# Attentional pairwise interactions on eight cores: one product instruction a step becomes two, one for each unit

## The chip, the cores and the metric

The kernel runs on all 8 cores of one Trainium2 chip; each takes 512 of the 4096 rows of the batch and does the same work on them, with no traffic between cores. The metric is the device time in microseconds of the slowest core.

## The reference, cut to what matters

```python
linear_part = jnp.sum(lin_table[x], axis=1)              # x: 4096 x 40 indices below 100000
embd = V_table[x]                                        # 40 fields of 64 numbers
pw = embd[:, :, None, :] * embd[:, None, :, :]           # every pair of fields
h = jax.nn.relu(jnp.einsum('bijk,ka->bija', pw, W1) + b1)
scores = jnp.einsum('bija,ao->bijo', h, W2) + b2
probs = jax.nn.softmax(scores, axis=2)
weighted_embd = jnp.sum(jnp.sum(probs * pw, axis=2), axis=1)
return jax.nn.sigmoid(linear_part + weighted_embd @ Wf + bf)[:, 0]
```

All in float32.

## The kernel before

A core has 512 rows of the batch: 2 groups (g) of 2 halves of 128. The two halves share the partitions (64 numbers of an embedding each). The 40 fields of a group make 10 blocks of 4 fields; pairs of blocks make the steps, 52 for a group and 104 in all: "cross" (block a with a later block b, 4 x 4 pairs of fields), "near" (pairs within two neighbouring blocks) and "far" (what is left of pairs within blocks). Per group there are 45 crosses, 5 nears and 2 fars. A cross or a near has 4 chunks of 512 columns, and so has the first far; the last far has one. Two chunks make a unit, and a unit is what the PE and ScalarE hand to each other; there are 206.

One step goes like this. VectorE multiplies the embeddings into a ring of 4 buffers, `prod` (function `product`, L449 for a cross, L454 to L456 for a near, L459 for a far), and signals `prod_ready` once for the step. The PE (`hidden`, L327) multiplies each unit with W1 into one of two pairs of PSUM banks and signals `z_done` for the unit. ScalarE (L411) adds the bias and takes the relu into a ring of 4, `hid`, and signals `hid_ready`. The PE (`scores`, L342) multiplies that with W2 one step later. VectorE may write a buffer of the ring once the PE is through with the step that used it 4 steps ago (a wait on `z_done`).

Ahead of it stands the gather: 160 indirect DMAs, each for one field of 128 rows, issued one after the other by POOL (L260) in the order of the fields, 8 for each block of 4 fields and two halves. Beyond the first ones, a gather waits until the one two before it has landed (IN_FLIGHT = 2), and some wait for a step of the PE (ASKED_AT). When the 8 of a block are there, the PE transposes them (`turn_fields`, L279), and ScalarE copies the result to `et` (L376), which VectorE's products read. The place of each such transposition in the PE's order is a table written by hand (TURNS): those of group 1 stand at steps 47, 48, 50, 52, 56, 60, 64, 68, 72 and 76. All engines work strictly in their written order.

Scores of 16 steps at a time are turned by the PE (`turn_scores`, L289) and copied by VectorE into a table (`keep_scores`, L516 to L531). From step 78 on the PE also makes the parts of a Gram matrix (`gram_part`, L313; VectorE scales its input at L478 and copies at L486, ScalarE at L384), then turns dots (L299, copied at L493). The softmax sums of both groups and the end are VectorE's (L543 to L569).

The diff touches `hidden`, where the PE waits for the products, and `product`.

Of the kernel before, what the change touches and what calls it, by code (L numbers as in the profile page):

```python
# [19 lines left out]
ALU = mybir.AluOpType  # L20
# [5 lines left out]
P = 128  # L26
BANK = 512
HALVES = 2
FPC = BANK // P
CORES = 8  # L30
CHUNKS = 4
# [33 lines left out]
def attentional_fm(nc, x_idx, lin_first, lin_last, W1, b1, W2, b2, Wf, bf, sorting, out):  # L65
# [6 lines left out]
    NS = len(STEPS)  # L72
# [6 lines left out]
    with ExitStack() as ctx:  # L79
# [3 lines left out]
        def sem(name):  # L83
            return ctx.enter_context(nc.semaphore(name))
# [48 lines left out]
        prod_ready = sem("prod_ready")  # L133
# [18 lines left out]
        def chunks_in(k):  # L152
            return STEPS[k][2] if STEPS[k][0] == "far" else CHUNKS

        def units_of(k):
            return [up for up in range(2) if 2 * up < chunks_in(k)]
# [3 lines left out]
        def unit(g, k, up):  # L160
            return UNITS.index((g, k, up))

        def units_before(step):

            return len([1 for g, k, _ in UNITS if g * NS + k < step])
# [43 lines left out]
        def et_ready(g, m):  # L209
            return emptied_count(ORDER.index(("et", g, m)))  # L210
# [56 lines left out]
        def _(pe):  # L267
# [49 lines left out]
            def hidden(g, k):  # L317
                for up in units_of(k):
                    u = unit(g, k, up)
                    if u >= ZRING:  # L320
                        pe.wait_ge(hid_ready, u - ZRING + 1)
                    pe.wait_ge(prod_ready, g * NS + k + 1)
                    for h in range(HALVES):
                        half = slice(K * h, K * (h + 1))
                        for xy in range(2):
                            q = min(2 * up + xy, chunks_in(k) - 1)
                            mm = nc.tensor.matmul(ps[K * xy:K * (xy + 1), 2 * (u % ZRING) + h, :], w1[half, :],  # L327
                                                  prod[half, (g * NS + k) % RING, q, :], start=True, stop=True)
                    mm.then_inc(z_done, 1)
# [22 lines left out]
            for s in range(G * NS):  # L352
                hidden(*divmod(s, NS))
                for n in turns_at(s, ("block",)):
                    turn_scores(n)
                for n in turns_at(s, ("et",)):
                    turn_fields(n)
                parts = turns_at(s, ("gram",))
                if parts:
                    gram_part(*parts)  # L360
                for n in turns_at(s, ("dot",)):
                    turn_dots(n)
                if s > 0:
                    scores(*divmod(s - 1, NS))
# [68 lines left out]
        def _(dve):  # L433
            def fields(g, m, n=1):

                return et[:, g, BANK * m:BANK * (m + n)].rearrange("p (m x) -> p m x", m=n)

            def product(s):
                g, k = divmod(s, NS)
                kind, a, b = STEPS[k]  # L440
                newest = {"cross": b, "near": 2 * a + 1, "far": 2 * (a + b) - 1}[kind]
                dve.wait_ge(emptied_act, et_ready(g, newest))
                if s >= RING:
                    dve.wait_ge(z_done, units_before(s - RING + 1))
                to = prod[:, s % RING]
                if kind == "cross":
                    one = et[:, g, BANK * a:BANK * (a + 1)].rearrange("p (i x) -> p i x", i=FPC)
                    other = et[:, g, BANK * b:BANK * (b + 1)].rearrange("p (q x) -> p q x", q=CHUNKS)
                    ins = nc.vector.tensor_tensor(to.rearrange("p q (i x) -> p q i x", i=FPC),  # L449
                                                  one.unsqueeze(1).to_broadcast([P, CHUNKS, FPC, P]),  # L450
                                                  other.unsqueeze(2).to_broadcast([P, CHUNKS, FPC, P]), ALU.mult)
                elif kind == "near":
                    both = fields(g, 2 * a, 2)
                    nc.vector.tensor_tensor(to[:, 0:2], both, both, ALU.mult)  # L454
                    nc.vector.tensor_tensor(to[:, 2:4, 0:BANK - P], both[:, :, 0:BANK - P], both[:, :, P:BANK], ALU.mult)
                    ins = nc.vector.tensor_tensor(to[:, 2:4, BANK - P:BANK], both[:, :, BANK - P:BANK], both[:, :, 0:P], ALU.mult)  # L456
                else:
                    every = fields(g, 2 * a, 2 * b)
                    ins = nc.vector.tensor_tensor(to[:, 0:b].rearrange("p q (m x) -> p (q m) x", m=2), every[:, :, 0:2 * P],  # L459
                                                  every[:, :, 2 * P:4 * P], ALU.mult)  # L460
                ins.then_inc(prod_ready, 1)

            def linear_part(g):
                for m in range(BLOCKS):
# [116 lines left out]
            for s in range(LAST + 1):  # L581
                product(s)
                if s == FIRST[BLOCKS - 1] + 2:
                    linear_part(0)
                if s == NEXT_AT[BLOCKS - 1] + 2:
                    linear_part(1)
                for n in turns_at(s - AHEAD, ("block",)):
                    keep_scores(n)
                for n in turns_at(s - AHEAD, ("gram",)):
                    if not by_act(ORDER[n]):  # L590
                        keep_gram(n)
                for n in turns_at(s - AHEAD, ("dot",)):
                    keep_dots(n)
                n = s - GRAM_AT - 1
                if 0 <= n < len(GRAM_PARTS):
                    scale_part(n)
                if s == NS + 8:
                    soft_start(0, 0)
                if s == NS + 10:
                    soft_start(0, 1)  # L600
                if s == NS + 17:
                    soft_total(0, 0)
                if s == NS + 19:
                    soft_total(0, 1)
# [52 lines left out]
```

## Time and profile before

| what | us |
|---|---|
| median of 3 runs | 480.77 (479.99 to 486.12) |
| the profiled execution, its own time | 484.82 |
| its span, the slowest core (core 2) | 483.2 |
| spans of the eight cores | 472.0 to 483.2 |

The profile is of one execution, taken on the slowest core. Times of its rows are microseconds from the start of the span unless marked ns. Engines: PE is TensorE's matmuls, PEld its loads of weights, DVE is VectorE, ACT is ScalarE, POOL is GpSimd. L449 is line 449 of the kernel. The granted clock is the share of full speed that TensorE was given.

### The profile page before, as it was taken

To read this page: it belongs to the slowest core of one execution; us is meant where nothing else is said; L and a number is where in the kernel's file an instruction comes from. 1 tells how busy PE (TensorE), PEld (TensorE's weight loads), DVE (VectorE), ACT (ScalarE), POOL (GpSimd) and SP (SyncE) were. 2 spreads that over 40 slices of the span, in tenths; PEclk is the share of its full clock that TensorE was granted. 3 is DMA by queue.
4 is the path that set the end of the run, shared out by engine and by line. 5 is a ranking of instruction groups with operands and counts; after the bars stand their busy time and mean duration, and the time that the engine had idled before them with its cause. 6 is when DMAs were issued, how large, how long until landed. Compare 5 with 4: busy or idle time off the path is not lost.

```text
span 483.2 us, 9796 instructions; the slowest of 8 cores (472.0 to 483.2 us)
## 1 busy us (share of the span) xinstructions
PE 374.7 (78%) x3721; PEld 127.0 (26%) x3721; DVE 315.1 (65%) x309; ACT 251.2 (52%) x257; POOL 242.9 (50%) x166
## 2 busy tenths in 40 slices
PE   0055397979999999993887957978999799999600
PEld 0011022222222222230222212222565463444100
DVE  0033257658877878754469719755887768774996
ACT  0132254645777777773455637654564355556502
POOL 5776577678787878867677866773000000000000
PEclk9998788988999999997799879988999899999955
DMA  1111101100000000010110010110000000000000
GB/s 23 25 19 25 19 17 18 19 17 15 18 12 18 15 17 14 14 19 15 19 18 18 12 21 14 18 19 8 3 4 3 3 3 1 1 1 1 1 0 0
DMA packets 6412, 6.14 MB, mean 13 GB/s; under 512 B 3676, under 2 KB 3808, under 8 KB 6368
## 3 DMA queue, kind: packets, MB, share of 16 engines
q0 software_dynamic: 5120, 5.34, 6.3%
q8 instruction: 32, 0.52, 0.5%
q1 hardware_dynamic: 1248, 0.19, 0.2%
q14 instruction: 12, 0.10, 0.1%
HBM read 5.51 MB, written 0.00 MB: 11 GB/s over the span
## 4 chain that ended last, share of the span: by engine, by line
PE 43%; issue 20%; DMA 14%; POOL 14%; DVE 7%; ACT 1%; POOLq 0%; DVEq 0%; ACTq 0%
PE ps L327 22%; POOL raw L260 14%; PE ps L342 11%; DMA raw<-lin_first,idx 8%; DMA raw<-lin_last,idx 6%; PE ps L313 5%; PE ps L299 2%; DVE dot L558 1%; DVE prod L449 1%; PE ps L279 1%; PE ps L289 1%; DVE summed L560 1%; DVE mx L543 1%; DVE total L551 1%; ACT hid L411 0%
## 5 line engine op out<-in xcount | busy, mean ns | idle before, releaser
L411 ACT ACTIVATE hid<-ps,b_col 128x1024 f32<-128x1024 f32 x206 | 220.5, 1117 | 126.6 <-PE ps L327 121.5
L449 DVE TENSOR_TENSOR prod<-et 128x2048 f32<-128x2048 f32 x90 | 203.4, 2286 | 104.1 <-ACT et L376 50.8
L327 PE MATMUL ps<-prod,w 64*64 64x512 f32 x1648 | 211.7, 630 | 9.8 <-DVE prod L449 8.9
L260 POOL DMA_INDIRECT raw<-lin_first,idx x80 | 122.4, 1530 | 51.0 <-issue 21.3
L260 POOL DMA_INDIRECT raw<-lin_last,idx x80 | 119.8, 1497 | 36.2 <-issue 27.3
L342 PE MATMUL ps<-hid,w_slot 128*32 128x512 f32 x824 | 117.9, 639 | 0.4 <-ACT hid L411 0.4
L327 PEld LDWEIGHTS ps<-prod,w 64*64 64x64 f32 x1648 | 56.3, 137 | 164.2 <-issue 162.0
L279 PE MATMUL ps<-ident,raw 128*128 128x128 f32 x80 | 16.4, 341 | 68.0 <-DMA raw<-lin_last,idx 68.0
L279 PEld LDWEIGHTS ps<-ident,raw 128*128 128x128 f32 x80 | 10.8, 171 | 83.5 <-issue 83.5
L342 PEld LDWEIGHTS ps<-hid,w_slot 128*32 128x32 f32 x824 | 16.7, 110 | 57.8 <-issue 55.6
L376 ACT COPY et<-ps 128x512 f32<-128x512 f32 x20 | 11.7, 585 | 35.9 <-PE ps L279 27.8
L313 PEld LDWEIGHTS ps<-scaled,et 64*40 64x40 f32 x1024 | 25.7, 192 | 8.2 <-issue 8.2
L313 PE MATMUL ps<-scaled,et 64*40 64x40 f32 x1024 | 25.2, 258 | 2.8 <-DVE table L525 2.8
L454 DVE TENSOR_TENSOR prod<-et 128x1024 f32<-128x1024 f32 x10 | 12.2, 1220 | 11.0 <-PE ps L327 11.0
L369 PE MATMUL ps<-ident,prob 128*4 128x128 f32 x1 | 0.4, 371 | 24.4 <-ACT prob L430 24.4
L486 DVE COPY raw<-ps 104x480 f32<-104x480 f32 (+1 forms) x11 | 7.1, 642 | 14.1 <-PE ps L313 14.1
L397 ACT ACTIVATE table<-table 128x800 f32<-128x800 f32 (+2 forms) x8 | 6.7, 864 | 16.7 <-DVE table L546 16.7
L493 DVE COPY dot<-ps 128x320 f32<-128x320 f32 x20 | 9.4, 491 | 8.6 <-PE ps L299 8.3
L391 ACT ACTIVATE stage<-ps,b_col 128x512 f32<-128x512 f32 x8 | 5.5, 687 | 18.1 <-PE ps L342 18.1
L478 DVE TENSOR_SCALAR scaled<-et,wf_col 128x960 f32<-128x960 f32 (+1 forms) x11 | 14.1, 1284 | 0.0
L384 ACT COPY raw<-ps 104x480 f32<-104x480 f32 (+1 forms) x11 | 6.0, 547 | 12.0 <-PE ps L313 11.9
L299 PEld LDWEIGHTS ps<-ident,raw 104*128 104x128 f32 x80 | 9.7, 205 | 8.1 <-issue 8.1
(36 smaller groups left out, 115.4 us busy)
## 6 DMA issues: line engine op xcount, KB each, us to landing
raw<-lin_first,idx POOLq DMA_INDIRECT x80, 3.4
raw<-lin_last,idx POOLq DMA_INDIRECT x80, 3.4
idx<-x_idx SPq DMA_DIRECT2D x2, 40.0 KB, 1.8
sorter<-sorting SPq DMA_DIRECT2D x1, 64.0 KB
w<-W SPq DMA_DIRECT2D x1, 32.0 KB
b_col<-b SPq DMA_DIRECT2D x2, 0.5 KB
w_col<-W SPq DMA_DIRECT2D x1, 0.5 KB
wf_col<-Wf SPq DMA_DIRECT2D x1, 0.5 KB
```

The lines of the kernel that those rows point to most:

```text
L260: nc.gpsimd.indirect_dma_start(out=raw[:, g, r // HALVES, ROW * (r % HALVES):ROW * (r % HALVES + 1)], out_offset=None, in_=(lin_first, lin ...
L279: mm = nc.tensor.transpose(ps[:, turn_bank(n), P * j:P * (j + 1)], raw[:, g, FPC * m + j, 1:1 + HALVES * K], ident[:])
L299: mm = nc.tensor.transpose(ps[:, turn_bank(n), P * j:P * j + GP], gram[h][0:GP, FPC * q + j:P * F:F], ident[0:GP, 0:GP])
L313: mm = nc.tensor.matmul(ps[GSTEP * g:GSTEP * g + F, turn_bank((first, second)[h]), F * r:F * (r + 1)], et[half, g, b + r:F * P:P], scaled[ ...
L327: mm = nc.tensor.matmul(ps[K * xy:K * (xy + 1), 2 * (u % ZRING) + h, :], w1[half, :], prod[half, (g * NS + k) % RING, q, :], start=True, s ...
L342: mm = nc.tensor.matmul(ps[32 * c:32 * c + 32, SCORE_BANKS[number % 2], :], w2_slot[:, 32 * t:32 * t + 32], hid[:, u % HRING, BANK * h:BAN ...
L376: nc.scalar.copy(et[:, g, BANK * m:BANK * (m + 1)], ps[:, turn_bank(n), :]).then_inc(emptied_act, 1)
L411: nc.scalar.activation(hid[:, u % HRING, :], z, ACT.Relu, bias=b1_col[:, 0:1]).then_inc(hid_ready, 1)
L449: ins = nc.vector.tensor_tensor(to.rearrange("p q (i x) -> p q i x", i=FPC), one.unsqueeze(1).to_broadcast([P, CHUNKS, FPC, P]), other.uns ...
L454: nc.vector.tensor_tensor(to[:, 0:2], both, both, ALU.mult)
L478: nc.vector.tensor_scalar(scaled[:, n % 2, :, 0:rows, :], et[:].rearrange("p g (f b) -> p g b f", b=P)[:, :, b:b + rows, :], wf_col[:, 0:1 ...
L493: nc.vector.tensor_copy(dot[:, :, h, FPC * q:FPC * (q + 1), :], src).then_inc(emptied_dve, 1)
```

## The change

Each cross step's product, one instruction of 2048 elements for each partition, is made by two of 1024, the first for chunks 0 and 1 (the step's first unit) and the second for chunks 2 and 3; each signals `prod_ready`. A near step keeps its three instructions; the first, which makes unit 0, now has a signal of its own, and the last signals for unit 1. A far step keeps its one instruction, which signals as many units as it has. The PE waits for the unit in place of the step: `prod_ready` now counts units.

```diff
--- before.py
+++ after.py
@@ -319,7 +319,7 @@
                     u = unit(g, k, up)
                     if u >= ZRING:
                         pe.wait_ge(hid_ready, u - ZRING + 1)
-                    pe.wait_ge(prod_ready, g * NS + k + 1)
+                    pe.wait_ge(prod_ready, u + 1)
                     for h in range(HALVES):
                         half = slice(K * h, K * (h + 1))
                         for xy in range(2):
@@ -436,6 +436,7 @@
                 return et[:, g, BANK * m:BANK * (m + n)].rearrange("p (m x) -> p m x", m=n)
 
             def product(s):
+
                 g, k = divmod(s, NS)
                 kind, a, b = STEPS[k]
                 newest = {"cross": b, "near": 2 * a + 1, "far": 2 * (a + b) - 1}[kind]
@@ -446,19 +447,22 @@
                 if kind == "cross":
                     one = et[:, g, BANK * a:BANK * (a + 1)].rearrange("p (i x) -> p i x", i=FPC)
                     other = et[:, g, BANK * b:BANK * (b + 1)].rearrange("p (q x) -> p q x", q=CHUNKS)
-                    ins = nc.vector.tensor_tensor(to.rearrange("p q (i x) -> p q i x", i=FPC),
-                                                  one.unsqueeze(1).to_broadcast([P, CHUNKS, FPC, P]),
-                                                  other.unsqueeze(2).to_broadcast([P, CHUNKS, FPC, P]), ALU.mult)
+                    for up in range(2):
+                        two = slice(2 * up, 2 * up + 2)
+                        nc.vector.tensor_tensor(to[:, two].rearrange("p q (i x) -> p q i x", i=FPC),
+                                                one.unsqueeze(1).to_broadcast([P, 2, FPC, P]),
+                                                other[:, two].unsqueeze(2).to_broadcast([P, 2, FPC, P]),
+                                                ALU.mult).then_inc(prod_ready, 1)
                 elif kind == "near":
                     both = fields(g, 2 * a, 2)
-                    nc.vector.tensor_tensor(to[:, 0:2], both, both, ALU.mult)
+                    nc.vector.tensor_tensor(to[:, 0:2], both, both, ALU.mult).then_inc(prod_ready, 1)
                     nc.vector.tensor_tensor(to[:, 2:4, 0:BANK - P], both[:, :, 0:BANK - P], both[:, :, P:BANK], ALU.mult)
-                    ins = nc.vector.tensor_tensor(to[:, 2:4, BANK - P:BANK], both[:, :, BANK - P:BANK], both[:, :, 0:P], ALU.mult)
+                    nc.vector.tensor_tensor(to[:, 2:4, BANK - P:BANK], both[:, :, BANK - P:BANK], both[:, :, 0:P],
+                                            ALU.mult).then_inc(prod_ready, 1)
                 else:
                     every = fields(g, 2 * a, 2 * b)
-                    ins = nc.vector.tensor_tensor(to[:, 0:b].rearrange("p q (m x) -> p (q m) x", m=2), every[:, :, 0:2 * P],
-                                                  every[:, :, 2 * P:4 * P], ALU.mult)
-                ins.then_inc(prod_ready, 1)
+                    nc.vector.tensor_tensor(to[:, 0:b].rearrange("p q (m x) -> p (q m) x", m=2), every[:, :, 0:2 * P],
+                                            every[:, :, 2 * P:4 * P], ALU.mult).then_inc(prod_ready, len(units_of(k)))
 
             def linear_part(g):
                 for m in range(BLOCKS):
```

## Rows read from the trace of the kernel before

**Rows 1.** The span of the profiled execution, from the head of the page

```profile
span 483.2 us, 9796 instructions; the slowest of 8 cores (472.0 to 483.2 us)
```

**Rows 2.** By stage: start:end, us, each engine's busy time, PE's granted clock, DMA

```profile
27.00:107.00 80.00, 56.22 (x392) 15.21 (x396) 40.45 (x24) 36.90 (x37) 56.22 (x40) 0.88 0.11 19
107.00:222.00 115.00, 114.48 (x928) 30.63 (x920) 90.66 (x89) 81.18 (x82) 91.54 (x51) 0.98 0.09 16
222.00:333.00 111.00, 82.27 (x617) 22.69 (x615) 66.69 (x67) 60.24 (x62) 77.33 (x53) 0.89 0.10 17
333.00:446.00 113.00, 110.23 (x1718) 53.84 (x1717) 85.71 (x88) 60.31 (x63) 0.00 (x0) 0.97 0.01 2
```

**Rows 3.** PE waits (us, times, longest): first 222 to 333, second whole span

```profile
PE ps L279 <- DMA raw<-lin_last,idx: 28.5, 7, 9.6
...
PE ps L327 <- DVE prod L449: 8.9, 4, 3.2
```

**Rows 4.** Timeline: start, us, instruction, [idle before <- releaser]; two turns

```profile
231.59 1.09 PE L279 MATMUL ps<-ident,raw 128*128 128x128 f32 x4 [9.58 <-DMA raw<-lin_last,idx]
...
332.76 0.63 PE L279 MATMUL ps<-ident,raw 128*128 128x128 f32 x4 [2.32 <-DMA raw<-lin_last,idx]
```

**Rows 5.** Timeline of POOL, gathers while VectorE is idle, the last too

```profile
227.87 0.94 POOL L260 DMA_INDIRECT raw<-lin_first,idx  x1 [1.01 <-DMA raw<-lin_first,idx]
...
231.11 0.94 POOL L260 DMA_INDIRECT raw<-lin_first,idx  x1 [1.04 <-DMA raw<-lin_first,idx]
...
330.23 0.94 POOL L260 DMA_INDIRECT raw<-lin_last,idx  x1 [1.05 <-DMA raw<-lin_last,idx]
```

**Rows 6.** Timeline of VectorE, then of POOL, 88 to 105 us

```profile
88.63 11.10 DVE L449 TENSOR_TENSOR prod<-et 128x2048 f32<-128x2048 f32 x5 [5.10 <-ACT et L376]
99.64 1.22 DVE L454 TENSOR_TENSOR prod<-et 128x1024 f32<-128x1024 f32 x1
100.78 0.95 DVE L455 TENSOR_TENSOR prod<-et 128x768 f32<-128x768 f32 x1
...
92.04 1.89 POOL L260 DMA_INDIRECT raw<-lin_last,idx  x1 [0.30 <-issue]
...
98.64 1.90 POOL L260 DMA_INDIRECT raw<-lin_last,idx  x1 [0.30 <-issue]
100.84 1.70 POOL L260 DMA_INDIRECT raw<-lin_first,idx  x1 [0.30 <-issue]
```

**Rows 7.** Timeline of VectorE and POOL in quiet steps, 139 to 146 us

```profile
139.52 2.29 DVE L449 TENSOR_TENSOR prod<-et 128x2048 f32<-128x2048 f32 x1 [0.58 <-PE ps L327]
140.06 2.57 POOL L260 DMA_INDIRECT raw<-lin_first,idx  x1 [0.30 <-issue]
...
142.40 2.29 DVE L449 TENSOR_TENSOR prod<-et 128x2048 f32<-128x2048 f32 x1 [0.58 <-PE ps L327]
142.94 2.57 POOL L260 DMA_INDIRECT raw<-lin_last,idx  x1 [0.30 <-issue]
```

**Rows 8.** Groups by form: instruction, count, busy us, mean ns, idle before

```profile
L449 DVE TENSOR_TENSOR prod<-et 128x2048 f32<-128x2048 f32 x90 | 203.4, 2286 | 104.1 <-ACT et L376 50.8 <-issue 38.2 <-PE ps L327 15.0
...
L454 DVE TENSOR_TENSOR prod<-et 128x1024 f32<-128x1024 f32 x10 | 12.2, 1220 | 11.0 <-PE ps L327 11.0
...
L289 PE MATMUL ps<-sorter,stage 128*128 128x128 f32 x64 | 9.2, 287 | 1.0 <-ACT stage L391 1.0
```

**Rows 9.** Timeline of VectorE and PE, Gram parts, 373 to 380 us

```profile
373.88 1.32 DVE L478 TENSOR_SCALAR scaled<-et,wf_col 128x960 f32<-128x960 f32 x1
...
379.90 1.34 PE L313 MATMUL ps<-scaled,et 64*40 64x40 f32 x49 [2.77 <-DVE table L525]
```

**Rows 10.** Timeline of VectorE and PE, first products of a block

```profile
57.89 6.69 DVE L449 TENSOR_TENSOR prod<-et 128x2048 f32<-128x2048 f32 x3 [11.29 <-ACT et L376]
...
74.63 8.89 DVE L449 TENSOR_TENSOR prod<-et 128x2048 f32<-128x2048 f32 x4 [7.71 <-ACT et L376]
...
77.07 3.37 PE L327 MATMUL ps<-prod,w 64*64 64x512 f32 x16 [2.90 <-DVE prod L449]
```

## The prediction

> **What bounds the kernel now.** I read the span and its stages first, then what the PE waited for, then the two engines that stand behind that wait. The span is 483.2 us on core 2 [rows 1]; the run it comes from took 484.8, which is 1.6 us around the span, and the median of the runs shown is 480.8, so the profiled one is 4.0 us above it. By stage [rows 2] the reader is to see: from 107 to 222 us the PE is busy 114.5 of 115 us at a granted clock of 0.98; from 222 to 333 it is busy 82.3 of 111 at 0.89; from 333 to 446 it is busy 110.2 of 113 at 0.97, and POOL has nothing left to do. So there is a PE-bound middle, a starved stretch ahead of 333, a PE-bound stretch behind it, and a tail on VectorE.
>
> What starves the PE from 222 to 333 is in its waits [rows 3]: 28.5 us in 7 waits of the transposes L279 for the gathered rows, and next to nothing else. Over the whole span the PE waited for VectorE's products only 8.9 us in 4 waits. The first and the last of the seven are [rows 4]: the PE could have gone on at 222.0 and got block 3 of the second group at 231.6 (9.58 of idle); the last block was turned at 332.8. That last turn is where the gather stops to matter: every us that it comes earlier is a us of the end, since the PE is the bound behind it.
>
> The gathers are issued one by one by POOL, and how long POOL spends on one depends on VectorE. With VectorE idle one takes 0.94 us, and the start of one to the start of the second after it takes 3.2 us (227.87 to 231.11), because two may be under way [rows 5]: 1.6 us per gather. With VectorE at products it is longer, and it ends at a fixed place. Five products back to back take 11.10 us, a start each 2.20 us, and end at 93.12 (the second) and 99.73 (the fifth); the gathers beside them end at 93.93 and 100.54, each 0.81 us after the end of a product [rows 6]. In the quiet steps, 2.87 us long (139.52 to 142.40), the products end at 141.81 and 144.69 and the gathers at 142.63 and 145.51, 0.82 behind [rows 7]. So a gather, 0.12 us after its start (0.94 less 0.82), stands still until the running product is over. The next product, which has by then begun, isn't delayed (the distance stays 2.20), and the gather goes on beside it. The price today: POOL's busy time is 56.2 us for 40 gathers, 91.5 for 51 and 77.3 for 53 in the three stages [rows 2]; less 0.945 each that is 18.4, 43.3 and 27.2 us of standing still, 0.46, 0.85 and 0.51 us for a gather.
>
> **What the change does, part by part.**
>
> (a) VectorE's own cost. A product of 2048 elements takes 2.286 us, one of 1024 takes 1.220 [rows 8], and back to back the next starts 1.14 us later (99.64 to 100.78 [rows 6]). Two halves take 2.28 start to start where one took 2.20: 0.08 us per step, 7 us of VectorE time over the 90 crosses. Its ends: 0 if the overlap of two halves were perfect, 0.15 (2 x 1.220 less 2.286) if they don't overlap at all; I take 0.08, which the row of the same length shows. In a step of 2.87 us VectorE has 0.58 us free [rows 7], so this is hidden by the PE's own matmuls. Where VectorE has more to do, in the stage from 333, its product (2.3) and its scaling (1.32, [rows 9]) and a copy still leave room in a step of 5 us. The one place without cover is the wait of 2.77 us for the copies of a block of scores at 379.9 [rows 9]: the product stands ahead of them, so +0.1 there. The near and far steps change only in their signals; nothing is moved in any queue. The PE's wait stays one wait per unit: no instruction is added there.
>
> (b) The first unit's earlier start. It pays where the PE stands for a product: 77.07 in [rows 10], where VectorE began at 74.63. The first half would be there 1.07 us earlier (2.286 less 1.220). There are four such waits in all [rows 3], 1.07 each, so 4 us at most; and it is bought back wherever the PE next waits for gathered rows. So (b) alone is worth between 0 and 4 us.
>
> (c) The gathers. This is the term that I expect to decide, and nothing in the change's words speaks of it: a product of half the length ends twice as often. Three regimes, from the rows:
> VectorE idle: 1.6 us per gather, before and after.
> Products back to back: today 2.20 (one gather per product). After: a gather let through at an end t is done at t + 0.82, the next starts 0.30 later [rows 7] and asks at t + 1.24. The next end is at t + 1.14, missed by 0.1; so it goes through at t + 2.28. A near step shows that this happens: the gather of 100.84 starts 0.02 before the 1024-element product ends at 100.86 and yet is done only 0.81 after the end of the following one [rows 6]. So 2.28 in place of 2.20, slightly worse, though the first gather of such a stretch gets away 1.1 us earlier.
> Quiet steps of 2.87 us: today 2.87 (one per step). After, with a step's halves ending 1.22 and 2.36 after its start and VectorE free to 2.87: a gather let through at 1.22 asks next at 2.46, free, and is done at 3.28. The third must wait for the first to land (end to next-but-one start is 2.3 us, 228.81 to 231.11 [rows 5]) and goes through at 5.23, the fourth at 6.96 (the first half of the third step), the fifth at 8.47, and so on: three per two steps, 1.91 us; with slower landings four per three steps, 2.15. I take 2.0.
> From 107 to 222 us the quiet steps hold about 12 gathers today (34 us); they would hold about 17. With some 1 us gained at the head of each of half a dozen busy stretches the stream is 7 to 8 gathers ahead at 222, which takes away the 9.6 us wait of [rows 4]. From 222 on 45 gathers are left. Their rate today is 111 / 53 = 2.09 us. Half of the 0.51 us of standing gone would be 1.84; some of that goes to waiting for landings, so I take 1.9. From 27 to 107 us the PE waits for rows again and again, and 18.4 us of standing lie in the stream; the stretches of products are short there, and what surely comes is the 1.1 us at the head of each. I count three of them between one block's rows and the next (the ones at 57.9 [rows 10], 74.6 and 88.6), so 3 us; the ends are 1 (one of them counts) and 6 (two thirds of half of 18.4).
> Sum for the last turn: 222 less 3, and 45 x 1.9 = 85.5, and 2.6 for the last to land and be seen (330.2 [rows 5] + 2.6 is today's 332.8 [rows 4]): 307, where it is 332.8: 26 us earlier. At a rate of 2.0 it is 21 us, at 1.8 it is 30.
>
> The Trainium skill, page "SBUF — State Buffer", section "Who interferes with whom", says two things that bear on this. One is that a VectorE instruction with two SBUF inputs and a GpSimd instruction that reads SBUF block each other for whole instructions, which is what the 0.81 and 0.82 above look like. The other, which it marks as inferred, is that tensor_tensor does not hold up the descriptor generation of a DMA from GpSimd's queue; by that the split could give the gathers nothing, and the sum would be (b) alone. The products here are tensor_tensor, and the gathers do stand still for them.
>
> The sum: 484.8 less 26, plus 0.1 is 459 for an execution like the profiled one, and 480.8 less 26 is **455 us** for the median.
>
> **The rivals.**
> R1, the PE becomes the bound all the way. Without any wait the last turn comes at 222 less 3 plus 24 steps of 2.87 (68.9), seven sets of transposes (0.63 each [rows 4]) and one turn of scores (64 matmuls take 9.2 us in eight turns [rows 8], 1.2 each), 74.5 us in all: 293.5, 39 us earlier, 442. For it: the stream is 7 to 8 gathers ahead at 222, and the waits' own damage goes with them (clock 0.89 against 0.98 [rows 2]). Against: it needs 8 gathers in 12.4 us, 1.55 each, and that is the rate with VectorE idle. Chance 0.17.
> R2, the split gives the gathers nothing: a gather isn't let in between the two halves, or two under way hold it back just as long. Then (b) stays, 0 to 4 us, and perhaps a few us of (c): 470 to 480, 477 at the centre. For it: in 107 to 222 only part of what stands still can be won, and no row shows products of 1024 in pairs over many steps. Against: the end of a single short product let a gather through (101.73, [rows 6]). Chance 0.20. The skill's sentence on tensor_tensor, in the same section of "SBUF — State Buffer", would have this outcome; the trace speaks against it as its reason.
> R3, slower: every request misses the next end and goes at the second, in all the steps, so that the rate is 2.28 everywhere. From 222 on that is 53 x (2.28 - 2.09) = 10 us, before it 51 x (2.28 - 2.25) = 1.5: 492. It decides from the point where VectorE has no free 0.5 us in a step. For it: the missed end of [rows 6]. Against: 0.58 us are free in the quiet steps. Chance 0.03.
>
> **How the numbers follow.** My forecast has 0.60 with its own range 447 to 466 (rates 1.8 to 2.05, early gain 1 to 6). R1 0.17, R2 0.20, R3 0.03. The range that leaves out 2 in 10: 443 to 473. Two per cent of 480.8 is 9.6 us, about what a measurement of this kernel can tell from no change: faster means under 471.2. Faster: 0.60 + 0.17 + a quarter of R2 = 0.82; within 2%: 0.15; slower 0.03.
>
> **What would show it.** In the profile after: the crosses of L449's place are 180 of about 1.22 us; POOL's busy time falls by some 40 us, with gathers that end 0.82 after the end of a half; in quiet steps there are three gathers in two steps; the waits of the transposes for rows from 222 on fall from 28.5 us to about 10; the last turn of fields is near 307; from there to the end nothing changes (150 us). It is wrong if a gather stands through both halves (R2), if POOL's distance is 2.28 in quiet steps too (R3), or if the transposes wait for nothing after 107 (R1).

## The result, and the profile after

The changed kernel takes 464.5 us (median of 4 runs, 458.4 to 466.7) against 480.7 (4 runs, 480.0 to 486.1) of the kernel before: the ratio is 0.956, 95% interval 0.942 to 0.970. The forecast was 455 with a range of 443 to 473. The ratio compares fast executions with fast ones and leaves out two of the changed kernel, 466.3 and 466.7 us, that took over 1.5% more than the fastest; by it the changed kernel stands at 459.5 us on this chip (480.7 x 0.956). The profiled execution took 458.4 us where the prediction had 459 for one like the profiled one before.

The profile's page of the changed kernel, its head, busy times and the groups of products and gathers (line engine op, forms and count, then busy us, mean ns, and the idle time before them):

```profile
span 456.8 us, 9886 instructions; the slowest of 8 cores (453.1 to 456.8 us)
...
PE 369.2 (81%) x3721; PEld 125.4 (27%) x3721; DVE 320.9 (70%) x399; ACT 250.7 (55%) x257; POOL 211.1 (46%) x166
...
L452 DVE TENSOR_TENSOR prod<-et 128x1024 f32<-128x1024 f32 x180 | 209.5, 1219 | 83.0 <-ACT et L376 70.9
...
L260 POOL DMA_INDIRECT raw<-lin_first,idx x80 | 103.8, 1298 | 54.1 <-DMA raw<-lin_first,idx 24.3
L260 POOL DMA_INDIRECT raw<-lin_last,idx x80 | 106.5, 1331 | 39.6 <-issue 19.3
```

The crosses are 180 products of 1.22 us where 90 took 2.29 [rows 8]; VectorE is busy 6 us longer in all (209.5 less 203.4). POOL's same 160 gathers take 210.3 us, and took 242.2.

Busy time by stage of the changed kernel, the stages cut where its own waits fall:

```profile
27.00:105.00 78.00, 59.31 (x416) 15.44 (x420) 43.28 (x41) 38.31 (x39) 54.84 (x42) 0.89 0.11 20
105.00:216.00 111.00, 111.00 (x916) 30.51 (x912) 91.67 (x121) 81.16 (x83) 78.34 (x55) 1.00 0.09 18
216.00:308.20 92.20, 78.71 (x612) 21.45 (x608) 68.00 (x87) 58.39 (x60) 60.06 (x47) 0.94 0.10 18
308.20:421.00 112.80, 109.96 (x1728) 54.34 (x1720) 86.83 (x112) 61.55 (x65) 0.00 (x0) 0.97 0.01 2
```

Against [rows 2], the stage that was starved, 111 us, takes 92; the PE-bound stage behind it has kept its length (112.8 for 113). In the starved stage the PE's waits for rows are 15 us shorter (below), and its own busy time fell too, from 82.3 to 78.7 us for 617 and 612 matmuls, at a granted clock of 0.94 in place of 0.89. Less 0.945 us for each gather, POOL stands still for 15.1, 26.4 and 15.6 us, where it was 18.4, 43.3 and 27.2.

Now the quiet steps, VectorE and then POOL, 180 to 190 us (start, us, instruction, idle before):

```profile
180.62 2.36 DVE L452 TENSOR_TENSOR prod<-et 128x1024 f32<-128x1024 f32 x2 [0.51 <-PE ps L327]
183.50 2.36 DVE L452 TENSOR_TENSOR prod<-et 128x1024 f32<-128x1024 f32 x2 [0.51 <-PE ps L327]
186.37 2.36 DVE L452 TENSOR_TENSOR prod<-et 128x1024 f32<-128x1024 f32 x2 [0.51 <-PE ps L327]
...
180.34 0.94 POOL L260 DMA_INDIRECT raw<-lin_last,idx  x1 [0.55 <-issue]
182.07 1.74 POOL L260 DMA_INDIRECT raw<-lin_first,idx  x1 [0.79 <-DMA raw<-lin_first,idx]
184.11 1.44 POOL L260 DMA_INDIRECT raw<-lin_last,idx  x1 [0.30 <-issue]
186.03 0.94 POOL L260 DMA_INDIRECT raw<-lin_first,idx  x1 [0.48 <-issue]
```

Three gathers start from 180.34 on before the one at 186.03, that is in two steps, where [rows 7] have one for each step; the second ends at 183.81, 0.83 after the second half (182.98), the third at 185.55, 0.83 after a first half (183.50 + 1.22). And a stretch without gaps, 86 to 97 us:

```profile
85.86 11.44 DVE L452 TENSOR_TENSOR prod<-et 128x1024 f32<-128x1024 f32 x10 [6.82 <-ACT et L376]
...
89.35 1.97 POOL L260 DMA_INDIRECT raw<-lin_first,idx  x1 [0.30 <-issue]
91.62 1.97 POOL L260 DMA_INDIRECT raw<-lin_last,idx  x1 [0.30 <-issue]
93.89 1.96 POOL L260 DMA_INDIRECT raw<-lin_first,idx  x1 [0.31 <-issue]
```

Here a gather starts every 2.27 us, one for two halves. The halves end 1.14 apart, at 89.36, 90.50 and so on. The gather of 89.35 can go 0.12 after its start at the earliest, so it misses the end at 89.36 by 0.11, goes at 90.50 and is done at 91.32. In [rows 6] it was 2.20. Last, the PE's waits for rows from 211 to 309 us, its waits for products over the whole span, and two turns of fields:

```profile
PE ps L279 <- DMA raw<-lin_last,idx: 13.5, 6, 3.5
...
PE ps L327 <- DVE prod L452: 4.3, 4, 2.2
...
214.02 0.66 PE L279 MATMUL ps<-ident,raw 128*128 128x128 f32 x4
...
307.35 0.63 PE L279 MATMUL ps<-ident,raw 128*128 128x128 f32 x4 [0.40 <-DMA raw<-lin_last,idx]
```

The turn at step 52, 231.59 after 9.58 of idle in [rows 4], is at 214.02 without a wait; the last one is at 307.35, and was at 332.76. The 28.5 us of waits [rows 3] have become 13.5.

### The profile page after: what moved, and what is told of

Read it like the earlier page. It is cut to its first block, busy times and chain, and to the rows that moved or that the text cites. A ratio compares the mean times of both kernels' runs of the same rounds, so it can differ in the third digit from the quotient of the medians.

```text
span 456.8 us, 9886 instructions; the slowest of 8 cores (453.1 to 456.8 us)
## 1 busy us (share of the span) xinstructions
PE 369.2 (81%) x3721; PEld 125.4 (27%) x3721; DVE 320.9 (70%) x399; ACT 250.7 (55%) x257; POOL 211.1 (46%) x166
## 4 chain that ended last, share of the span: by engine, by line
PE 57%; DMA 14%; issue 12%; POOL 8%; DVE 7%; ACT 0%; POOLq 0%; DVEq 0%; ACTq 0%
PE ps L327 30%; PE ps L342 16%; POOL raw L260 8%; DMA raw<-lin_first,idx 7%; DMA raw<-lin_last,idx 7%; PE ps L313 5%; PE ps L299 2%; PE ps L279 2%; DVE dot L562 2%; PE ps L289 1%; DVE summed L564 1%; DVE mx L547 1%; DVE total L555 1%; DVE prod L452 1%; DVE table L521 1%
## 5 line engine op out<-in xcount | busy, mean ns | idle before, releaser
L452 DVE TENSOR_TENSOR prod<-et 128x1024 f32<-128x1024 f32 x180 | 209.5, 1219 | 83.0 <-ACT et L376 70.9
L327 PE MATMUL ps<-prod,w 64*64 64x512 f32 x1648 | 209.4, 623 | 4.8 <-DVE prod L452 4.3
L260 POOL DMA_INDIRECT raw<-lin_first,idx x80 | 103.8, 1298 | 54.1 <-DMA raw<-lin_first,idx 24.3
L260 POOL DMA_INDIRECT raw<-lin_last,idx x80 | 106.5, 1331 | 39.6 <-issue 19.3
L342 PE MATMUL ps<-hid,w_slot 128*32 128x512 f32 x824 | 116.2, 632 | 0.4 <-ACT hid L411 0.4
L279 PE MATMUL ps<-ident,raw 128*128 128x128 f32 x80 | 15.1, 319 | 52.2 <-DMA raw<-lin_last,idx 52.2
L490 DVE COPY raw<-ps 104x480 f32<-104x480 f32 (+1 forms) x11 | 7.1, 641 | 12.4 <-PE ps L313 12.4
L458 DVE TENSOR_TENSOR prod<-et 128x1024 f32<-128x1024 f32 x10 | 12.2, 1220 | 4.5 <-PE ps L327 4.5
L299 PE MATMUL ps<-ident,raw 104*128 104x104 f32 x80 | 11.4, 285 | 0.0
```

What stands on the lines that cost most here:

```text
L260: nc.gpsimd.indirect_dma_start(out=raw[:, g, r // HALVES, ROW * (r % HALVES):ROW * (r % HALVES + 1)], out_offset=None, in_=(lin_first, lin ...
L279: mm = nc.tensor.transpose(ps[:, turn_bank(n), P * j:P * (j + 1)], raw[:, g, FPC * m + j, 1:1 + HALVES * K], ident[:])
L299: mm = nc.tensor.transpose(ps[:, turn_bank(n), P * j:P * j + GP], gram[h][0:GP, FPC * q + j:P * F:F], ident[0:GP, 0:GP])
L342: mm = nc.tensor.matmul(ps[32 * c:32 * c + 32, SCORE_BANKS[number % 2], :], w2_slot[:, 32 * t:32 * t + 32], hid[:, u % HRING, BANK * h:BAN ...
L452: nc.vector.tensor_tensor(to[:, two].rearrange("p q (i x) -> p q i x", i=FPC), one.unsqueeze(1).to_broadcast([P, 2, FPC, P]), other[:, two ...
L458: nc.vector.tensor_tensor(to[:, 0:2], both, both, ALU.mult).then_inc(prod_ready, 1)
```

## The experiments

Two theories stand against each other. G: the gain is the gathers', which stand still only to the end of a half. H: the gain is the earlier hand-over of the first unit to the PE, which is what the per-unit signal looks made for. The runs are in four sets, each on one chip, in which the kernel before took 480.7, 488.9, 484.8 and 492.8 us in the median and 480.0, 482.0, 480.0 and 486.6 at its lowest; so each run is compared with the kernel before in its own set. Ratios with an interval are like the one of the result; where there is none, medians and lowest times are given side by side.

**Halves without the early signal.**

```diff
-                        nc.vector.tensor_tensor(to[:, two].rearrange("p q (i x) -> p q i x", i=FPC),
+                        ins = nc.vector.tensor_tensor(to[:, two].rearrange("p q (i x) -> p q i x", i=FPC),
...
-                                                ALU.mult).then_inc(prod_ready, 1)
+                                                ALU.mult)
+                    ins.then_inc(prod_ready, 2)
```

In a near step the last instruction signals both units likewise.

> The halves stay, but both units are signalled by the second half (a near step's by its last instruction), so the PE gets a step's first unit no earlier than before. Theory G (the gathers gain, because they stand still only to the end of a half): the time stays within 4 us of the changed kernel, 460 to 468 us, and POOL's busy time stays near 211 us. Theory H (the gain is the earlier hand-over to the PE): the time goes back to 476 to 481 us.

460.6 us (459.1 to 462.4), ratio 0.950, interval 0.940 to 0.960: no slower than the changed kernel. Its PE waits for products 9.3 us in 4 waits (8.9 before the change, 4.3 after it), and the gain is still there; POOL is busy 212.9 us with the gathers. H falls.

**Split only while POOL gathers, and only after it.**

```diff
-                    for up in range(2):
-                        two = slice(2 * up, 2 * up + 2)
+                    for first, n in ((0, 2), (2, 2)) if s < 76 else ((0, 4),):
+                        some = slice(first, first + n)
...
```

The other run has `s >= 76` there.

> Crosses are split in steps 0 to 75 only, where POOL still gathers; from step 76 on they are one instruction. Theory G: the same as the changed kernel, within 1 us (458 to 466). Theory H: a part of the gain goes with the 21 crosses of the end, 1 us or more.

465.3 us, ratio 0.959 (0.948 to 0.971). On the same chip the halves with the late signal had 460.6 and 0.950, and the intervals overlap: most of the gain is there. That it is whole isn't shown. All four of these runs (462.8 to 467.5 us) lie above all four of the other (459.1 to 462.4), some 4 us, more than the one us that I had allowed. The hand-over can't be what is missing, as the run with the late signal has none; what it is stays open.

> The other way round: one instruction for each cross up to step 75, two from step 76 on, where no gather is left; near steps signal unit by unit throughout. Theory G: the time of the kernel before, 479 to 482 us, and POOL's busy time near 240 us. Theory H: a quarter of the gain, some 475 us. Either way it shows the cost of halves without any gather beside them: at most 1 us.

The median is 491.1 us beside 488.9 for the kernel before, the lowest 482.6 beside 482.0: nothing gained, and no cost of halves that shows. The gathers take 235.7 us of POOL again. Both as G has it.

**Which part of the gather the gain comes from.** The same edit with `s < NS` (steps 0 to 51), and with `NS <= s < 76`:

> Crosses split in steps 0 to 51 alone (group 0). Theory G by the prediction's sum: the lead at 222 us stays (3 us ahead of 107, the wait of 9.6 us at step 52 gone), the rate from there is the old one, 2.09 us for each of 45 gathers: the last turn of fields at 219 + 94 + 2.6 = 316, 17 us earlier than before, two thirds of the gain. If the lead is given back, the gain is that of no more than 5 us.

> Crosses split in steps 52 to 75 alone. Theory G: the wait at step 52 stays (the turn at 231.6), and the 48 gathers left at some 1.9 us bring the last turn to 322 to 325, 8 to 10 us earlier than before. Together with the run that splits group 0 alone this should make up the whole gain, 26 us, if the two parts add.

Ratios 0.972 (0.961 to 0.983) and 0.992 (0.988 to 0.997), so 14 us (8 to 19) and 4 us (2 to 6) of 484.8. The last turn of fields of the slowest core in each run's profile:

```profile
316.59 0.72 PE L279 MATMUL ps<-ident,raw 128*128 128x128 f32 x4 [1.17 <-DMA raw<-lin_last,idx]
```

and, with 52 to 75 split,

```profile
231.15 1.09 PE L279 MATMUL ps<-ident,raw 128*128 128x128 f32 x4 [5.99 <-DMA raw<-lin_last,idx]
...
326.89 1.09 PE L279 MATMUL ps<-ident,raw 128*128 128x128 f32 x4 [5.52 <-DMA raw<-lin_last,idx]
```

316 and 322 to 325 had been worked out: the first came out, the second is 2 us late. Over the eight cores of each profile the last turn has a median of 327.3 before and 306.5 after the change, and 315.2 and 322.8 in these two runs. So the parts make up 12 and 4.5 of 21 us: nearly the whole, and the larger part comes from the products of group 0. The lead is built up from 27 us on; from 107 us to step 52 the PE of the kernel before waits for rows 0.4 us in all, and there too the stream gets ahead: on the slowest cores 42 gathers in 78 us and 55 in 111, where it was 40 in 80 and 51 in 115 [rows 2]. No run splits these two stages from each other.

**Quarters.**

```diff
+                    for q in range(CHUNKS):
+                        ins = nc.vector.tensor_tensor(to[:, q].rearrange("p (i x) -> p i x", i=FPC), one,
+                                                      other[:, q].unsqueeze(1).to_broadcast([P, FPC, P]), ALU.mult)
+                        if q % 2:
+                            ins.then_inc(prod_ready, 1)
```

> Four products of 512 elements for each cross in place of two of 1024, signals still one for each unit. Theory G: ends come every 0.60 us, so in a stretch without gaps a gather that asks 1.24 us after the last end goes through at the third end, 1.81 us, in place of 2.27; the gathers from step 52 on need 1.75 us each in place of 1.95, the last turn of fields comes 6 to 10 us earlier than in the changed kernel, and the time is 450 to 458 us, though each cross costs VectorE another 0.13 us. Theory H, or a gather stream held by landings alone: no gain over halves, 460 to 468, or some us worse.

457.6 us (453.0 to 465.6) beside 488.9, the lowest 453.0 beside 482.0. Halves with the late signal took 460.6 (459.1 to 462.4) on the same chip. Quarters may be some 7 us better: two of their four executions, 453.0 and 453.8, lie below all of these, in the range worked out, but the other two, 461.4 and 465.6, do not, so it isn't settled. The cores of the profiled run tell why they scatter. Core 6 has a span of 434.2 us, its PE waits for nothing from 211 to 290 us, and its last turn is at 285.75. On core 2 a single gather goes only at the 15th end after it asked (POOL, then VectorE):

```profile
272.77 9.68 POOL L260 DMA_INDIRECT raw<-lin_first,idx  x1 [1.05 <-PE ps L327]
...
271.92 9.72 DVE L451 TENSOR_TENSOR prod<-et 128x512 f32<-128x512 f32 x16
```

The 16 quarters end at 281.64, the gather at 282.45. These are counts over all eight cores of each trace, where a gather is held when it takes over 1.0 us. Before and after the change every held one went at the first end of a product after it asked (625 and 614 of them, the first gather of each core left out). With quarters 17 were passed over; the worst went at the 23rd end and took 14.5 us. The last turns came at 286 (core 6, where none was passed over) to 302 us.

**One half and two quarters**, against the passing over:

```diff
+                    for first, n, signal in ((0, 2, 1), (2, 1, 0), (3, 1, 1)):
```

> Each cross as one product of 1024 elements and two of 512; signals one for each unit. With quarters a few gathers stood through 12 to 23 ends of back-to-back products; with halves every one went at the first end after it asked. If what lets a gather be passed over is a chain of short products, a longer one in each step should keep that from happening: no gather over 3 us. Ends come 1.14, 0.60 and 0.60 us apart; a gather let through at 0 asks at 1.24 and goes at 1.74, then at 3.48, then at 5.82: 1.94 us each in place of 2.27. Time 448 to 456 us. If halves were near the best already, it stays at 458 to 466.

462.3 us beside 492.8, the lowest 458.7 beside 486.6, a gain like that of quarters; 448 to 456 was not reached. The expectation on the cause failed: on two cores four gathers were passed over, one for 14 us on core 3, which is the core that set the time (464.3 us; four others had 438 to 444). A longer product in the step is not enough.

**Four gathers under way**, on the kernel before and on the changed one:

```diff
-IN_FLIGHT = 2
+IN_FLIGHT = 4
...
-                            rows_there[g][r // (FPC * HALVES)][r % HALVES], 16)
+                            rows_there[g][r // 8][r % IN_FLIGHT], 16)
```

Everything that waits for rows waits for the four semaphores of the block.

> The kernel before with four gathers under way in place of two, each with a signal that is its own among them. If the standing behind products is what limits it, quiet steps still take one gather each (2.87 us) and stretches without gaps 2.20; only where VectorE is idle does a gather go at 1.25 us in place of 1.6. So a gain of 5 to 12 us, less than the halves give. If landings limit it, the gain is as large as that of the halves or larger, 16 us or more.

> The changed kernel with four gathers under way. Quiet steps: the third gather no longer waits for the first to land, so two per step, 1.43 us each, in place of three in two steps. By that the stream keeps ahead of the PE from 107 us to its end, the transposes wait for nothing there, the last turn of fields comes near 294 to 298, and the time is 446 to 452 us. If something else holds the stream (stretches without gaps at 2.27, the gathers' own landing in order), the last turn stays near 305.

484.5 and 486.7 us beside 484.8: no gain for either in the time of the slowest core, and both expectations missed it. But the two halves of the chip part. Cores of the changed kernel with four under way:

```profile
core 3: 476.2 us, clock 0.931
core 4: 425.6 us, clock 0.964
core 5: 426.4 us, clock 0.957
core 6: 426.6 us, clock 0.957
core 7: 424.3 us, clock 0.968
```

On cores 4 to 7 it does what was said and more: from 100 us on the PE of core 4 waits for no rows, the last turn is at 276.98, and the span is 30 us below the changed kernel's. That is the prediction's R1, on half of the chip. On cores 0 to 3 (462 to 476 us) something else is late, below.

The kernel before, with its whole products and four under way, parts in the same way:

```profile
core 2: 482.4 us, clock 0.907
...
core 6: 450.0 us, clock 0.939
core 7: 446.5 us, clock 0.951
...
297.62 0.63 PE L279 MATMUL ps<-ident,raw 128*128 128x128 f32 x4 [2.79 <-DMA raw<-lin_last,idx]
```

The last row is the last turn of core 7, which in the kernel before took 475.0 us and had it at 324.6. By the expectation's own words (16 us or more if landings limit it), on these cores waiting for landings limits the kernel as much as the standing does, and the expected 5 to 12 us were too few. On core 7 POOL's idle time before its gathers fell from 87.0 to 45.9 us, while the gathers themselves took longer, 248.3 us for 234.1, as they still stand behind whole products. Halving the products takes away the other part: on the slowest cores the gathers went from 242.2 to 210.3 us, and the idle time before them rose, from 87.2 to 93.7. The changed kernel with four under way has both, and 425 us on cores 4 to 7.

**Without POOL's waits for the PE:**

```diff
-                    if (g, r) in ASKED_AT:
-                        pool.wait_ge(z_done, units_before(ASKED_AT[g, r]))
```

> The changed kernel without POOL's waits for a step of the PE (ASKED_AT), two gathers under way as before. The trace of the changed kernel shows the stream behind those marks nearly everywhere, so by theory G nothing changes: 460 to 467 us, last turn near 307. If the waits of ASKED_AT held the faster stream back (a mark reached too late), the time falls by 5 us or more.

473.1 us beside 492.8, the lowest 463.5 beside 486.6, a ratio of 0.953. The median lies above the expected 460 to 467, and the kernel before is slower in this set too. Last turns at 305 to 313 us. The marks of ASKED_AT do not hold the stream back, as G has it.

**Two under way from the first gather on.** Before, `FREE = 16` lets 16 gathers more go ahead of any landing; here it is 0. This is set against the late relus:

> The changed kernel with two gathers under way from the first one on, where the first 18 were free to go at 1.25 us each. In several runs the relu on one die waits up to 18 us longer, at 33 to 55 us, than the end of the matmuls that it waits for. If that comes from the burst of gathers at the start, no relu between 30 and 60 us starts more than 1 us after its matmuls, on any core; the start itself costs 16 x 0.35 = 5 to 6 us more, and the time is 464 to 472 us. If the late starts stay, they have another cause.

470.8 us beside 492.8, last turns at 311 to 318 us. The lowest is 469.9, 6 us above that of the run before it, as expected of the slower start. On no core does a relu start more than 1 us after its matmuls. What is meant by late, in the changed kernel on core 3, 28 to 48 us (PE, then ScalarE):

```profile
27.92 3.69 PE L327 MATMUL ps<-prod,w 64*64 64x512 f32 x16 [2.20 <-DVE prod L452]
35.77 1.99 PE L327 MATMUL ps<-prod,w 64*64 64x512 f32 x8 [4.16 <-ACT hid L411]
...
34.41 1.11 ACT L411 ACTIVATE hid<-ps,b_col 128x1024 f32<-128x1024 f32 x1 [8.00 <-issue]
44.00 1.12 ACT L411 ACTIVATE hid<-ps,b_col 128x1024 f32<-128x1024 f32 x1 [8.48 <-remote]
46.99 1.11 ACT L411 ACTIVATE hid<-ps,b_col 128x1024 f32<-128x1024 f32 x1 [1.88 <-remote]
```

The second unit's matmuls are done at 31.6 (the profile models these ends) and its relu starts at 44.0, 12.4 us later, with ScalarE idle. The trace has the PE's signal, `z_done`, for this unit at 43.92 only; on core 4, where no relu is late, it is there 0.03 to 0.04 us after the matmuls. Core 3 loses nothing by it in the end (455.1 us, core 4 456.8).

## Why the prediction was right, and where its size was off

The mechanism. The gathers, not the hand-over, carry the gain: shown by the late signal (0.950 with H's cause removed), by the split from step 76 on (nothing) and by the profile. The Trainium skill's inferred sentence, that tensor_tensor does not hold up a DMA whose descriptors GpSimd writes ("SBUF — State Buffer", section "Who interferes with whom"), does not hold for these gathers: 625 of them in one execution stood to the end of a tensor_tensor. The same section's statement on two SBUF inputs does hold, on POOL's side; on VectorE's none was seen, as the 90 products of the profiled core took 2.27 to 2.29 us each, with gathers beside them and without.

The regimes. Stretches without gaps: 2.28 forecast, 2.27 measured. Quiet steps: 1.91 to 2.15 forecast, 1.90 (three in two steps) in the stretch shown.

The sums. Lead at step 52: the 9.6 us wait gone, as forecast. Ahead of it 3 us were allowed; the turn at 105.4 moved to 101.2, and the one at step 50 from 216.5 to 208.5. So this term was too small on the slowest cores, 8 us where it had 3 (1 to 6). The stream itself was as forecast: at 219 us 44 gathers were left (45), they took 1.95 us each (1.9), and the last turn came at 307.35 (307). As the PE got there earlier than forecast, it waited longer for rows, 13.5 us and not about 10. POOL's busy time was to fall by some 40 us and fell by 32; in stretches without gaps a held gather still stands 1.03 us (1.97 less 0.94), no less than before (1.89 less 0.94). VectorE's cost was to be 7 us, hidden, and is 6, hidden. The first unit's earlier start, 0 to 4 us, can't be told from nothing: the run without it is no slower. The wait behind the block of scores, 2.77 [rows 9], is 2.84.

The term that was off is the last step, from the profiled execution to the median. The profiled executions went from 484.8 to 458.4, 26.4 us where 26 was forecast; by the ratio the gain is 21 us (480.7 less 459.5). The profiled execution before lay 4 us above its median, and I carried its whole gain over to the median; but the one after lies below its own, and the other execution after that the ratio counts took 462.8. The cores show where the 5 us are. Before, the last turns of the eight cores spread from 322.2 to 332.8, after from 305.3 to 307.8, and their median moved by 21 us; the spans' median moved by 22 (477.6 to 455.2). The slowest core, on which all the rows stand, gained more than a core in the middle. Why the cores of the kernel before lie so far apart is open.

Rivals. R1 did not happen here, as some 13 us of waits stay, but four under way gives it on cores 4 to 7, with the last turn at 277 where R1 had 293.5. What the prediction left out is that the waits for landings are worth as much as the standing. R2 is excluded by the traces. R3's pace is real, but only in the stretches without gaps.

## What to carry to other kernels

If GpSimd issues indirect DMAs beside VectorE instructions with two SBUF inputs (float32 tensor_tensor here), compare the end of each DMA's issue with the ends of those instructions: a fixed distance (0.82 us here) means that the length of VectorE's instruction sets the pace of the gather, and halving one costs VectorE 0.08 us. Work out where the next request falls against the next end before choosing the length: with 1.14 us between ends a request 1.24 us later loses a whole one. Look at how many DMAs may be under way too, core by core: with four, two of the cores gained 22.0 and 28.5 us even with whole products. And look for the gain upstream of the visible wait: two thirds of it came from the products of group 0, ahead of step 52.

## What was not expected of the hardware

Short products one after the other can pass a gather over: 17 times with quarters, up to 14.5 us, while with single products of 2048 it never happened in the traces here and with halves once (4.0 us, in the run with two under way from the start). With quarters the core where none was passed over took 434.2 us, the one where only one was, for 4.25 us, 438.3, and the six with one of 8.6 us or more 444.6 to 451.5. Why one is passed over is open.

The PE's signals can come late on one die. In every profiled execution with 18 free gathers at the start some relus on one die, never on both, start 1 to 14.5 us after their matmuls, mostly at 32 to 55 us; with four under way throughout the latest of them is 20 us late, and it comes back on cores 0 to 3, up to 26 us late in the kernel before (at 244 us) and over 6 in the changed one (at 153 us, where the next product waits as long as the relu). With two under way from the start it was on no core. So it goes with gathers that follow each other at 1.25 us; whether it is their signals that hold up the PE's was not tested, nor why it is one die.
